# Summing x on GpSimd, and regrouping the start of a fused graph-attention kernel

### What does this kernel compute?

```python
in_fts = jnp.einsum('ne,he->nh', inlayer2, W1)
f1 = in_fts @ w2 + b2
f2 = in_fts @ w3 + b3
logits = adj_mat * (f1[:, None] + f2[None, :])
bias_mat = -1e9 * (1.0 - (adj_mat > 0).astype(jnp.float32))
coefs = jax.nn.softmax(jax.nn.leaky_relu(logits, 0.01) + bias_mat, axis=1)
x = layernorm(x + coefs @ x)
# then
x = layernorm(x + relu(((inv_deg[:, None] * A_prime) @ x) @ W.T + b))   # A_prime = a*adj + (1-a) on the diagonal
x = layernorm(x + chebyshev(x, adj, theta))        # K = 5
x = layernorm(x + adj @ x)
```

### What was edited?

GpSimd no longer issues the 4 summing transfers. It adds the staged chunks of x with three 128 x 1024 additions and halves the result with three more; it also makes the scaled high and low halves, which were VectorE's and ScalarE's. Loads 4 to 9 are issued without a stop between them, and loads 16 and 17 go ahead of 14 and 15. The SyncE queue waits for the first adjacency load before it issues the third and fourth quarter of inlayer2 and x behind them. f rows 4 to 7 and the turns that follow come later between tiles, as do some low halves of y. The lone-row products of the first span move into the second span, the norm steps, scale steps and joins move by a few tiles, and the general path's TensorE part becomes a loop.

```diff
@@ sync
             for c in range(SPANS):
+                if c == 2:
+                    sp.wait_ge(adj_in[0], 16)
                 sp.dma_start(in2[:, c, :, :], in2_t[:, c, :, :]).then_inc(in2_in[c], 16)
@@ gpsimd
+            added = [0]
+            def x_step(ins):
+                added[0] += 1
+                ins.then_inc(x_added, 1)
+                pool.wait_ge(x_added, added[0])
             def add_x(k):
-                if k >= 1:
-                    pool.wait_ge(x_wide_in, 16 * k)
-                pool.dma_start(x_wide.rearrange("p (t d) -> p t d", t=CHUNK_TILES),
-                               x_nodes[:, k * CHUNK_TILES:(k + 1) * CHUNK_TILES, :],
-                               accum_op=ALU.add if k >= 1 else ALU.bypass).then_inc(x_wide_in, 16)
+                pool.wait_ge(x_in[k], 16)
+                more = x_stage[:, k * CHUNK_TILES:(k + 1) * CHUNK_TILES, :].rearrange("p t d -> p (t d)")
+                before = x_stage[:, 0:CHUNK_TILES, :].rearrange("p t d -> p (t d)") if k == 1 else x_wide
+                x_step(nc.gpsimd.tensor_tensor(x_wide, before, more, ALU.add))
+            def finish_x():
+                width = CHUNK_TILES * D // 2
+                while width >= D:
+                    x_step(nc.gpsimd.tensor_tensor(x_wide[:, 0:width], x_wide[:, 0:width], x_wide[:, width:2 * width],
+                                                   ALU.add))
+                    width //= 2
+                nc.gpsimd.tensor_scalar(x_alone[:, 0:D], x_wide[:, 0:D], ALONE, 1.0, ALU.mult, ALU.mult)
+                x_step(nc.gpsimd.tensor_scalar(alone_x[:, 0, 0:D], x_wide[:, 0:D], ALONE_X, 1.0, ALU.mult, ALU.mult))
+                x_step(nc.gpsimd.tensor_scalar(x_wide[:, 0:D], x_wide[:, 0:D], ALONE_X, 1.0, ALU.mult, ALU.mult))
+                nc.gpsimd.tensor_tensor(alone_x[:, 1, 0:D], x_wide[:, 0:D], alone_x[:, 0, 0:D], ALU.subtract)\
+                    .then_inc(x_alone_ready, 1)
@@
             pool.wait_ge(x_in[0], 16)
-            add_x(0)
-            for load in range(4, 8):
+            for load in range(4, 10):
                 load_adj(load)
-            add_x(1)
-            load_adj(8)
-            load_adj(9)
-            add_x(2)
+            for k in range(1, SPANS):
+                add_x(k)
             pool.wait_ge(f_row_done, QUADS)
-            for load in range(10, LOADS):
+            for load in range(10, 14):
+                load_adj(load)
+            finish_x()
+            for load in (16, 17, 14, 15, *range(18, LOADS)):
                 if load == 14:
                     pool.wait_ge(y_ready, T)
                 load_adj(load)
-                if load == 11:
-                    add_x(SPANS - 1)
@@ vector (sum_x and alone_low are gone)
-            COLS_AT = {0: 2, 1: 3, 3: 4, 5: 5, 8: 6, 10: 7}
-            R_AT = {1: 1, 4: 2, 8: 3, 12: 4}
-            Y_AT = {0: 0, 1: 2, 2: 4, 3: 6, 4: 8, 5: 10, 6: 12, 7: 14, 9: 16, 10: 18, 11: 20, 12: 22, 13: 24, 14: 26, 15: 28, 16: 30}
+            COLS_AT = {0: 2, 1: 3, 5: 4, 7: 5, 9: 6, 11: 7}
+            R_AT = {1: 1, 4: 2, 9: 3, 13: 4}
+            Y_AT = {0: 0, 1: 2, 2: 4, 3: 6, 4: 8, 5: 10, 6: 12, 7: 14, 10: 16, 11: 18, 12: 20, 13: 22, 15: 24, 16: 26, 17: 28,
+                    18: 30}
@@
-                    if n == T + 10:
+                    if n == T + 8:
                         norm_steps()
-                    if n == SUM_X_AT:
-                        sum_x()
-                    if n == SUM_X_AT + 3:
-                        alone_low()
-                    if n == T + 30:
+                    if n == 2 * T + 12:
                         part_scale_steps()
@@ tensor
-            TURN_AFTER = {0: 3, 1: 4, 3: 5, 6: 6, 8: 7}
-            ROW_AFTER = {3: 6, 4: 7}
+            TURN_AFTER = {0: 3, 3: 4, 5: 5, 7: 6, 9: 7}
+            ROW_AFTER = {1: 4, 2: 5, 4: 6, 6: 7}
@@
             turn_f(2)
-            f_row(4)
-            f_row(5)
@@
                 if c >= 2:
-                    pe.wait_ge(h1_ready, SPAN_TILES * (c - 1))
-                groups = FIRST_GROUPS if c == 0 else 1
+                    pe.wait_ge(att_scaled, SPAN_TILES * (c - 1))
+                groups = (FIRST_GROUPS, ALONE_GROUPS, 1, 1)[c]
@@
+                    if c == 1 and j == ALONE_GROUPS * UNROLL - 1:
+                        alone(0)
@@ general path
-                for c in range(SPANS):
+                with pe.Fori(0, SPANS) as c:
```

More of the change, by code:

```diff
@@ L210, in gnn_kernel @@
         y_ready = sem("y_ready")
-        x_wide_in = sem("x_wide_in")
-        x_summed = sem("x_summed")
-        alone_high_ready = sem("alone_high_ready")
+        x_added = sem("x_added")
         y_squared = sem("y_squared")
@@ L291, in gnn_kernel @@
         UNROLL = SLOTS
-        LIMITS_AT = 30
-        RESIDUAL_AT = (27, 45, 61)
+        LIMITS_AT = 38
+        RESIDUAL_AT = (36, 50, 63)
         FIRST_GROUPS = 5
+        ALONE_GROUPS = 2
         EXP_GROUPS = ((0, 4), (4, 8), (8, 16), (16, 24), (24, 32))
@@ L543, in _ @@
             f_row(3)
-            f_row(4)
             e_and_r(2)
             y_high(2)
+            f_row(4)
             f_row(5)
@@ L559, in _, with y_norms @@
             fix_u(1)
[L560 to L566, removed]
+            def y_norms():
+                act.wait_ge(y_high_ready, T)
+                act.wait_ge(x_alone_ready, 1)
+                nc.scalar.activation(y_squares, y_parts[:, :, 0, 0:D], ACT.Square, accum_out=limits[:, 4:5])\
+                    .then_inc(y_squared, 1)
+            y_norms()
             def att_root(c):
@@ L582, in _ @@
                     act.wait_ge(norms_done, 1)
+                else:
+                    act.wait_ge(h1_ready, SPAN_TILES * c)
                 for t in range(SPAN_TILES):
@@ L853, in att_norm @@
                    ALU.subtract, ALU.mult).then_inc(h1_ready, 1)
[L855 to L865, removed]
             def h1_low(tiles, highs, quads):
@@ L881, in _ @@
             r_low(0)
-            SUM_X_AT = 27
             U_AT = {23: 2, 25: 3, T + 2: 4, T + 4: 5, 2 * T + 2: 6, 2 * T + 4: 7}
-            COLS_AT = {0: 2, 1: 3, 3: 4, 5: 5, 8: 6, 10: 7}
-            R_AT = {1: 1, 4: 2, 8: 3, 12: 4}
-            Y_AT = {0: 0, 1: 2, 2: 4, 3: 6, 4: 8, 5: 10, 6: 12, 7: 14, 9: 16, 10: 18, 11: 20, 12: 22, 13: 24, 14: 26, 15: 28, 16: 30}
-            JOIN_AT, SHIFT_AT = 5, {1: 28, 2: 28, 3: 24}
+            COLS_AT = {0: 2, 1: 3, 5: 4, 7: 5, 9: 6, 11: 7}
+            R_AT = {1: 1, 4: 2, 9: 3, 13: 4}
+            Y_AT = {0: 0, 1: 2, 2: 4, 3: 6, 4: 8, 5: 10, 6: 12, 7: 14, 10: 16, 11: 18, 12: 20, 13: 22, 15: 24, 16: 26, 17: 28,
+                    18: 30}
+            JOIN_AT, SHIFT_AT = {T + 12: 0, 2 * T + 5: 1, 3 * T + 5: 2}, {2 * T + 8: 0, 3 * T + 4: 1, 3 * T + 22: 2}
             H1_LOW_AT = {2 * T + 14: 0, 3 * T + 12: 1, 4 * T - 1: 2}
@@ L914, in _ @@
                         flag_steps()
[L915 to L919, removed]
+                    if n in JOIN_AT:
+                        att_inverse(JOIN_AT[n])
+                    if n in SHIFT_AT:
+                        att_shift(SHIFT_AT[n])
                     if n in H1_LOW_AT:
@@ L1257, in weigh, with alone @@
                 last.then_inc(weight_used, 1)
-            TURN_AFTER = {0: 3, 1: 4, 3: 5, 6: 6, 8: 7}
-            ROW_AFTER = {3: 6, 4: 7}
+            def alone(c):
+                if c == 0:
+                    pe.wait_ge(const_ready, 5)
+                    pe.wait_ge(x_alone_ready, 1)
+                for t in range(SPAN_TILES):
+                    for q in range(2):
+                        last = mm(att_acc(c, t), alone_row, alone_x[:, q, :], start=False, stop=False,
+                                  skip_group_check=True)
+                last.then_inc(att_done, 1)
+            TURN_AFTER = {0: 3, 3: 4, 5: 5, 7: 6, 9: 7}
+            ROW_AFTER = {1: 4, 2: 5, 4: 6, 6: 7}
             warm(WARM[1])
@@ L1294, in _ @@
                         weigh(c, group * UNROLL + k, k)
[L1295 to L1302, removed]
+                if c >= 1:
+                    alone(c)
             pe.wait_ge(flag_ready, 1)
```

### What did one profiled run look like?

The page is one execution under the profiler, slowest core; times in us unless marked ns, Lnnn a source line. Parts: engine busy times, 40 slices in busy tenths (PEclk is TensorE's granted clock), DMA queues, the critical chain, the costliest instruction groups (busy, mean ns, idle before and its releaser), DMA issues.

```text
span 943.6 us, 20771 instructions
## 1 busy us (share of the span) xinstructions
PE 926.1 (98%) x9342; PEld 795.4 (84%) x9342; DVE 422.4 (45%) x964; ACT 135.5 (14%) x371; POOL 52.1 (6%) x86
## 2 busy tenths in 40 slices
PE   8989999998999999999999999999999999999997
PEld 5889999994565569999999999999999999988886
DVE  3999999983556353211112122221223334243233
ACT  5524424040011000000000000000000000000000
POOL 3133232100000000000000000000000000000000
PEclk9999999999999999999999999999999999999999
DMA  9999999940000000000000000000000000000000
GB/s 298 149 128 106 117 106 117 109 63 2 1 1 2 1 1 1 1 1 1 1 1 1 1 1 1 1 1 1 1 1 1 1 1 1 1 12 13 23 23 23
DMA packets 24748, 31.13 MB, mean 33 GB/s; under 512 B 1504, under 2 KB 22496, under 8 KB 24160
## 3 DMA queue, kind: packets, MB, share of 16 engines
q0 software_dynamic: 18416, 20.45, 20.7%
q1 hardware_dynamic: 5968, 9.44, 2.8%
q10 hardware_dynamic: 288, 0.13, 0.1%
HBM read 78.25 MB, written 2.10 MB: 85 GB/s over the span
## 4 chain that ended last, share of the span: by engine, by line
PE 91%; DMA 5%; issue 2%; DVE 1%; POOL 0%; ACT 0%; SPq 0%; DVEq 0%; POOLq 0%
PE bank L1444 59%; PE bank L1346 12%; PE bank L1255 5%; PE bank L1253 5%; PE bank L1256 5%; PE bank L1458 3%; DMA work<-x_nodes 3%; DMA adj<-in_t 1%; PE bank L1359 1%; PE bank L1378 1%; DMA adj<-adj_blocks 1%; DVE work L715 1%; PE bank L1336 0%; PE bank L1300 0%; PE bank L1368 0%
## 5 line engine op out<-in xcount | busy, mean ns | idle before, releaser
L1444 PE MATMUL bank<-work,adj 128*128 128x256 f16 x5120 | 580.7, 273 | 0.0
L1444 PEld LDWEIGHTS bank<-work,adj 128*128 128x128 fp8e4 x5120 | 501.2, 98 | 56.7
L1253 PE MATMUL bank<-xh,work 128*128 (+1 forms) x1024 | 175.2, 220 | 5.9 <-DVE work L715 5.1
L1161 DVE SCALAR_TENSOR_TENSOR h<-bank,scales,h 128x256 f32<-128x256 f32 x64 | 30.9, 482 | 333.6 <-ACT h L683 333.5
L1256 PE MATMUL bank<-xh,work 128*128 (+1 forms) x1024 | 175.1, 220 | 0.0
L1255 PE MATMUL bank<-xh,work 128*128 (+1 forms) x1024 | 175.1, 220 | 0.0
L715 DVE SCALAR_TENSOR_TENSOR work<-h,r_words,adj 128x1024 f32<-128x1024 f32 x128 | 159.2, 1280 | 10.4 <-DMA adj<-adj_blocks 4.1
L1346 PE MATMUL bank<-adj,work 128*128 128x512 fp8e4 x512 | 116.2, 382 | 0.0
L1253 PEld LDWEIGHTS bank<-xh,work 128*128 128x128 f16 x1024 | 100.2, 98 | 8.8 <-issue 6.9
L1255 PEld LDWEIGHTS bank<-xh,work 128*128 128x128 f16 x1024 | 100.2, 98 | 0.7 <-issue 0.7
L1256 PEld LDWEIGHTS bank<-xh,work 128*128 128x128 f16 x1024 | 100.2, 98 | 0.0
(11 more groups left out here) (165 smaller groups left out, 378.3 us busy)
## 6 DMA issues: line engine op xcount, KB each, us to landing
adj<-adj_blocks POOLq DMA_DIRECT2D x64, 256.0 KB, 19.6
adj<-in_t SPq DMA_DIRECT2D x4, 1024.0 KB, 9.7
adj<-x_nodes SPq DMA_DIRECT2D x4, 512.0 KB, 15.9
work<-x_nodes POOLq DMA_DIRECT2D x4, 512.0 KB, 9.7
out<-h SPq DMA_DIRECT2D x7, 256.0 KB, 2.3
tmp<-x_nodes POOLq DMA_DIRECT2D x3, 512.0 KB, 17.7
tmp<-x_nodes SPq DMA_DIRECT2D x1, 512.0 KB, 3.5
th<-theta SPq DMA_DIRECT2D x1, 320.0 KB, 24.0
```

The source lines that it names most:

```text
L1161: last = stt(new_b3[:, 2 * pair:2 * pair + 2, :], sums(n)[pair][:, :, 0, :], scale, low_sums(n, pair), ALU.mult, ALU.add)
L1253: mm(att_acc(c, t), top, y_top, start=(first and t % PER_BANK == 0), stop=False, skip_group_check=True)
L1444: last = mm(sums(n)[u // 2][:, u % 2, :, :].rearrange("p q d -> p (q d)"), adj3[:, j, t * P:(t + 1) * P], src[:, j, :, :].rearrange("p q d ...
```

### What were the times without the change?

| what | us |
|---|---|
| median of 3 runs | 945.69 |
| profiled execution, its own time | 945.37 |
| profiled execution, span | 943.6 |
| TensorE busy | 926.1 (98%) |
| VectorE busy | 422.4 (45%) |
| ScalarE busy | 135.5 (14%) |
| GpSimd busy | 52.1 (6%) |

### Faster or slower?

About level: a run takes 0.3% less time than it did.

The changed kernel takes 942.63 us (median of 9 runs, 941.07 to 944.21), the kernel before 945.54 us (9 runs, 943.55 to 946.95): ratio 0.997, 95% interval 0.9959 to 0.9981. The 2.9 us lie inside the forecast range, but not where the forecast put them.

What follows compares the result with a forecast made beforehand. The prediction took VectorE to bound the attention until about 70 us and TensorE after that. Its terms, 3.6 + 3.0 + 0.5 - 3.5 = 3.6 us saved, gave 942.0 us, between 938.0 and 945.5.

Steps and rivals of the forecast that it cites:

- The branch: TensorE's jump over the general path: the looped path may shorten the 3.17 us there; 0.5 us counted as saved.
- The first 70 us: Attention's start, where VectorE was taken as the bound: nearly all of the 3.6 us net saving was placed here.
- taking the sum over x and its gap off VectorE: VectorE before tile 28: a 1.82 us gap and a 1.93 us sum go; about 3.6 us saved.
- the earlier start: VectorE's first multiply: holding two input loads behind the first adjacency load starts it up to 3.4 us earlier; 3 counted.
- GpSimd's additions: Adds that no row prices, while VectorE sets the pace: they may block its two-input multiplies; 3.5 us counted as lost.
- the f rows that move behind the first tiles fill slack of TensorE: TensorE's early attention work: the moved f rows fit into its idle time; no cost counted.
- The bound: Attention: VectorE bounds it until tile 28 is ready at about 71.2 us, then TensorE at 1.36 us a tile.

### Why the time was right and the reasons were not

The main cause of the 2.9 us is the loop in TensorE's general path, a branch that is never entered. With that one line changed in the kernel before, it took 940.84 us against about 945.6, 4.8 us less; with the path written out again in the changed kernel it took 948.93 us, 6.3 us more than with the loop. The rest of the change, taken together, is a loss: 1.8 us with the loop in both kernels (942.63 against 940.84, with intervals that overlap a little) and 3.4 us with the path written out in both (948.93 against 945.54).

- **The branch.** The prediction counted 0.5 us for it, and gave no reason for the size. This is the step that failed most: the wait there went from 3.17 to 0.27 us, and the clock, which had fallen after it (0.84 and 0.73 granted in the 8 us around it), stayed full, which gave 1.50 us more. In all that is 4.4 us, almost nine times the term. In the two kernels with the path written out, everything behind the attention took 730.7 and 732.4 us; in all six with a loop of any length, 726.2 to 726.3. That the length jumped over decides is shown by the runs; what TensorE waits for is not. The Trainium skill, in "Runtime: NRT & Kernel Launch", section "Instruction fetch mechanics", says that a taken branch whose target lies outside the fetched window stalls until the target has been fetched. A wait that is there at full length and gone at half of it agrees with that, but no trace here ties it to a fetch.

- **The first 70 us.** The prediction had 3.6 us from taking the sum over x and its gap off VectorE, 3.0 us from the earlier start and 3.5 us lost to GpSimd's additions: 3.1 us gained. The profiled attention ended 0.75 us later instead. The traces give the three terms as follows, each from one profile, so they are estimates. In the five traces of kernels with GpSimd's sum, the changed one among them, the attention ended 154.0 us after tile 19 was ready (tiles are those of 128 source nodes, counted from 0). In the kernel before, tile 19 was ready at 55.32, which would let the attention end at 209.3; tile 28, late by the gap and the sum, made it 212.87. So taking these two away was worth 3.5 us, as predicted. The earlier start was worth only 0.4 us: with the sum put back on the DMA queue and VectorE, the first multiply began 3.9 us earlier than before the change (15.03 against 18.94), but tile 19 was ready at 54.96. VectorE waited 4.8 us for f rows turned into columns on the way, in place of 0.8. GpSimd's additions then cost 4.6 us (tile 19 at 59.58). 3.5 + 0.4 - 4.6 is 0.7 us lost. So the second step that failed is "the f rows that move behind the first tiles fill slack of TensorE", a term put at nothing: together with the held loads they took back nearly all of the earlier start. The hold can't be dropped by itself either. Without it the changed kernel took 946.54 us, 3.9 us more, since TensorE then had no f row to make around 18 us and ran its next work at 1.2 GHz (0.50 granted). A kernel with the f rows in their old places and the loads held was not tried, and what the hold is worth there stays open.

- **GpSimd against VectorE.** The prediction allowed for GpSimd's additions to block VectorE's two-input instructions, and they did; the size was low. Between 26 and 47 us the held instructions took about 7.2 us more than their like elsewhere: 3.45 on two low halves of y at 33.30, 1.93 on the subtraction at 39.81, 1.8 on four others. Not all of it was time lost, as VectorE would have waited for f rows in a part of it: without the additions tile 19 was ready 4.6 us earlier, and narrowing them to an eighth gave 2.9 us (939.72 us). In the Trainium skill, "SBUF — State Buffer", section "Who interferes with whom", a VectorE instruction with two SBUF inputs contends with a GpSimd instruction that reads SBUF, over ports that are an exclusive lock. The trace agrees, and in both directions: GpSimd's second addition, begun 0.02 us after a VectorE multiply, took 3.46 us in place of 2.35 and ended at 34.77, and the low half that was waiting ended at 34.92; the third ended at 37.20, and the next low half at 37.35.

- **Whether the sum should have moved** stays open. With it put back the changed kernel took 946.94 us, 4.3 us more, but that kernel kept the new order of the loads, in which tile 28 waited 2.55 us for its load and TensorE's clock then stood at 0.50. These two cost some 6.2 us by its trace, more than the whole difference.

- **The bound.** That TensorE rules at 1.36 us a tile once VectorE has caught up was right (44.4 us a span in both). But the point where it takes over moved from tile 28 to tile 19, and time saved on VectorE behind tile 19 no longer counted. The prediction had only tile 28 in view. It should have kept the largest of (time ready + tiles left x 1.36 us) over all tiles.

So the forecast of 942.0 us met 942.63 us by luck: the first 70 us were overrated by 3.9 us, and the branch was underrated by as much.

### What carries over to other kernels?

Where a profile shows microseconds of wait with no named cause at a branch on the engine that sets the end, shorten the code jumped over with a loop before anything is rescheduled, and count the clock behind the gap as well, even if that code is never entered. Moving elementwise work to GpSimd is paid in VectorE's two-input instructions, so put it where VectorE has slack. Holding a load back moves everything that is made from it, so follow that chain to its end before the earlier start is counted. When two engines take turns as the bound, take the latest of all hand-over points, not the one that the chain shows.

### What did the runs show of the hardware that was not expected?

- The jump over TensorE's skipped path left a wait of 3.17 and 3.48 us at full length, 0.27 us at half and 0.18 to 0.27 us at a quarter of it. Where between half and all it sets in was not tried.
- After idle stretches of 3.17 and 3.48 us TensorE's granted clock was at its lower level for a part of the next 8 us, and the same 120 products took 26.28 and 27.71 us instead of 24.78: 1.50 and 2.93 us on top of the wait. A gap of 3.98 us in the middle of the attention cost about as much again behind it (some 3.7 us).
- GpSimd adds 128 x 1024 fp32 elements in 2.35 us when VectorE leaves it alone, against 1.22 to 1.28 us of a VectorE instruction of that size. The Trainium skill gives 4497 ns for an fp32 add of twice the length ("GPSIMD Engine Reference", "Elementwise — side-by-side cycle accounting"); half of it, 2.25 us, is an estimate, and the measured 2.35 us is near it.
